# Attention maxima spread block-diagonally: one 512-column selection matmul per expert instead of four of 128

## What was changed

The copy of the turned maxima multiplies them with a mask `own`, which is 1 where the row of mx belongs to the token block. mxT grows from 128 to 4 x 128 columns, block-diagonal over the blocks. sel shrinks from eight patterns to two (one for each i of the pair). The selection is one matmul of 512 columns per expert, ahead of all score matmuls of this step.

```diff
-        sel = sb("sel", [P, 2 * NU, P], F32R)
+        sel = sb("sel", [P, 2, P], F32R)
-        mxT = [sb(f"mxT{k}", [P, P], F32R) for k in range(2)]
+        mxT = [sb(f"mxT{k}", [P, NU, P], F32R) for k in range(2)]
...
+            nc.vector.tensor_reduce(sums_of_pick[:, :], pick[:, :].rearrange("p (r b) -> p r b", r=2), AX.X, ALU.add)\
+              .then_inc(setup, 1)
+            nc.vector.tensor_reduce(own[:, :], pick[:, :].rearrange("p (r b) -> p b r", r=2), AX.X, ALU.add)\
+              .then_inc(setup, 1)
...
-                        read(t, nc.vector.tensor_copy(mxT[p % 2][:, :], bank[:, 1, 0:P]), use)
+                        read(t, nc.vector.tensor_tensor(
+                            mxT[p % 2][:, :, :],
+                            bank[:, 1, 0:P].rearrange("p (a q) -> p a q", a=1).to_broadcast([P, NU, P]),
+                            own[:, :].rearrange("p (b a) -> p b a", a=1).to_broadcast([P, NU, P]), ALU.mult), use)
...
                         m = mxT[i // 2 % 2]
+                        for e in range(E1):
+                            nc.tensor.matmul(S[:, e, :], sel[rows_of(e), i % 2, :],
+                                             m[rows_of(e), :, :].rearrange("p b q -> p (b q)"), start=True, stop=False)
                         for b in range(NU):
                             for e in range(E1):
-                                nc.tensor.matmul(S[:, e, tokens(b)], sel[rows_of(e), NU * (i % 2) + b, :],
-                                                 m[rows_of(e), :], start=True, stop=False)
-                            for e in range(E1):
                                 last = nc.tensor.matmul(S[:, e, tokens(b)], qkT[1][rows_of(e), i, tokens(b)],
-                                                        qkT[0][rows_of(e), i, tokens(b)], start=False, stop=True)
+                                                        qkT[0][rows_of(e), i, tokens(b)], start=False, stop=(b == NU - 1))
```

More of the change, by code:

```diff
@@ L1519, in attention @@
         pick = sb("pick", [P, 2 * NU])
-        sel = sb("sel", [P, 2 * NU, P], F32R)
+        sums_of_pick = sb("sums_of_pick", [P, 2])
+        own = sb("own", [P, NU])
+        sel = sb("sel", [P, 2, P], F32R)
         low = sb("low", [P, 1])
@@ L1592, in attention @@
         N_CONST = 13
-        SETUP = 21
+        SETUP = 23
         def written(eng, t, use):
@@ L1715, in _ @@
             dve.wait_ge(setup, 17)
-            nc.vector.tensor_copy(sel[:, :, :], pick[:, :].rearrange("p (k a) -> p k a", a=1)
-                                  .to_broadcast([P, 2 * NU, P])).then_inc(setup, 1)
+            nc.vector.tensor_reduce(sums_of_pick[:, :], pick[:, :].rearrange("p (r b) -> p r b", r=2), AX.X, ALU.add)\
+              .then_inc(setup, 1)
+            nc.vector.tensor_reduce(own[:, :], pick[:, :].rearrange("p (r b) -> p b r", r=2), AX.X, ALU.add)\
+              .then_inc(setup, 1)
+            dve.wait_ge(setup, 19)
+            nc.vector.tensor_copy(sel[:, :, :], sums_of_pick[:, :].rearrange("p (k a) -> p k a", a=1)
+                                  .to_broadcast([P, 2, P])).then_inc(setup, 1)
             dve.wait_ge(products, 1)
```

## What the kernel has to compute

```python
xc = xn.reshape(B, T, C, DC)                       # C = 4 chunks of 64
qkv = jnp.einsum('btcd,ekd->btcek', xc, qkv_w)     # E = 4 experts
qkv = qkv.reshape(B, T, C, E, 3, H, DH)            # H = 2 heads of 32
q, k, v = ...
attn = jnp.einsum('bcehtd,bcehsd->bcehts', q, k) * scale
attn = jax.nn.softmax(attn, axis=-1)
y = jnp.einsum('bcehts,bcehsd->bcehtd', attn, v)
y = jnp.einsum('btced,eod->btceo', y, proj_w) + proj_b
out = jnp.einsum('btceo,bte->btco', y, gate).reshape(B, T, D)
return residual + out @ out_w.T
```

## The kernel as it stood

| | |
|---|---|
| median of three runs | 5562.29 us |
| the profiled execution's own time | 5566.11 us |
| its span | 5564.3 us |
| TensorE matmul busy | 4849.6 us (87%) |
| VectorE busy | 2729.0 us (49%) |
| ScalarE busy | 1951.2 us (35%) |
| mean granted TensorE clock | 0.947 of full speed |
| VectorE maxima (L1818), 512 instructions | 601.1 us busy, 514.4 us idle before them |
| selection matmuls (L2007), 4096 | 331.8 us busy, 212.6 us idle before them |
| score matmuls (L2010), 8192 instructions | 386.8 us busy |

### Profiler output for the unedited kernel

One profiled execution on the slowest core, in us unless ns is written; L12 is line 12 of the kernel. 1 busy time (PEld: TensorE's weight loads), 2 busy tenths in 40 slices (PEclk: granted clock), 3 DMA queues, 4 the chain that ended last, 5 costly groups with the idle time before them and its releaser, 6 DMA issues. The chain is left out here.

```text
span 5564.3 us, 121964 instructions
## 1 busy us (share of the span) xinstructions
PE 4849.6 (87%) x49748; PEld 3694.4 (66%) x49748; DVE 2729.0 (49%) x5445; ACT 1951.2 (35%) x2675; POOL 1123.4 (20%) x1220
## 2 busy tenths in 40 slices
PE   6777786999999959999997888888888888888887
PEld 5666675888888848888885555555555555555554
DVE  4555653222222248778784444444544454445453
ACT  1111111111111125555553444444444444444443
POOL 2332332111111123444341111110111011101110
PEclk8888887999999979999998999999999999999999
DMA  3444332122112112212211000000000000000000
GB/s 75 66 66 66 66 68 79 54 60 63 57 58 51 35 60 65 66 57 64 64 60 34 10 15 16 17 13 17 13 17 17 14 13 17 14 17 13 17 13 13
DMA packets 200941, 222.60 MB, mean 40 GB/s; under 512 B 23696, under 2 KB 183440, under 8 KB 200528
## 3 DMA queue, kind: packets, MB, share of 16 engines
q1 hardware_dynamic: 182624, 178.46, 12.3%
q0 software_dynamic: 17920, 37.84, 2.8%
HBM read 128.10 MB, written 88.29 MB: 39 GB/s over the span
## 5 line engine op out<-in xcount | busy, mean ns | idle before, releaser
L1818 DVE TENSOR_REDUCE d_mx<-d_S 128x8 f32<-128x1024 f32 x512 | 601.1, 1216 | 514.4 <-PE d_S L1991 514.3
L1889 ACT ACTIVATE d_pt<-d_S 128x1024 f32<-128x1024 f32 x512 | 496.4, 1021 | 497.9 <-PE d_S L2010 497.9
L855 PE MATMUL b_yp<-b_w,b_mid 128*128 128x256 f32 x2560 | 562.1, 380 | 2.0 <-issue 1.4
L855 PEld LDWEIGHTS b_yp<-b_w,b_mid 128*128 128x128 f32 x2560 | 483.1, 190 | 74.6 <-issue 10.6
L2007 PE MATMUL d_S<-d_mxT,d_sel 32*128 32x128 f32 x4096 | 331.8, 313 | 212.6 <-DVE d_mx L1818 120.2
L1287 PE MATMUL c_yp<-c_w,c_hid 128*128 128x256 f32 x2048 | 464.9, 380 | 0.9 <-DVE c_x L1187 0.9
L1287 PEld LDWEIGHTS c_yp<-c_w,c_hid 128*128 128x128 f32 x2048 | 384.2, 190 | 65.2 <-issue 16.1
L2007 PEld LDWEIGHTS d_S<-d_mxT,d_sel 32*128 32x128 f32 x4096 | 207.5, 191 | 290.7 <-DVE d_mx L1818 186.2
L766 ACT ACTIVATE b_mid<-b_mp,b_b 128x512 f32<-128x512 f32 x160 | 110.3, 689 | 807.7 <-PE b_mp L129 807.7
L2010 PE MATMUL d_S<-d_qT,d_kT 32*128 32x128 f32 x8192 | 386.8, 304 | 0.0
L1991 PEld LDWEIGHTS d_S<-d_kT,d_qT 32*128 32x128 f32 x8192 | 252.4, 186 | 161.9 <-issue 128.1
(11 more groups left out here) (206 smaller groups left out, 9082.0 us busy)
## 6 DMA issues: line engine op xcount, KB each, us to landing
expert_rows<-b_y SPq DMA_DIRECT2D x40, 512.0 KB, 2.7
a_x<-in_x SPq DMA_DIRECT2D x32, 512.0 KB, 7.9
x_rows<-a_x SPq DMA_DIRECT2D x32, 512.0 KB, 6.9
x1n_rows<-a_x1n SPq DMA_DIRECT2D x32, 512.0 KB, 8.7
b_w<-in_ew SPq DMA_DIRECT2D x16, 1024.0 KB, 5.5
c_x<-x_rows SPq DMA_DIRECT2D x32, 512.0 KB, 3.9
x_rows<-c_x SPq DMA_DIRECT2D x32, 512.0 KB, 2.9
d_x<-x_rows SPq DMA_DIRECT2D x32, 512.0 KB, 3.8
```

The costliest lines, as they stand in the source:

```text
L855: last = nc.tensor.matmul(yp[g.u][t // 2][:, t % 2, :], mid[g.u][:, f, t * P:(t + 1) * P], w2[e.u][:, f, :], start=(f == 0), stop=(f == FT ...
L1818: nc.vector.tensor_reduce(m[:, 2 * k:2 * k + 2, NU * r:NU * r + NU], S[:, 2 * k:2 * k + 2, :].rearrange("p e (b s) -> p e b s", b=NU), AX. ...
L1889: nc.scalar.activation(pt[i % 2][:, 2 * k:2 * k + 2, :], S[:, 2 * k:2 * k + 2, :], ACT.Exp, scale=SCALE).then_inc(e_ok.sem, 1)
```

## Measured

Run time stayed within half a per cent, up by 0.27%.

The change makes the kernel slightly slower: 5583.56 us against 5566.75 us before (medians of twelve runs each), a ratio of 1.0027 with a 95% interval of 1.0017 to 1.0038. That is 15 to 17 us more, where 22 us less were forecast. The mean granted clock of TensorE was 0.940 to 0.944 of full speed in the twelve runs of the changed kernel; it was 0.947 in the profile before, and 0.945 to 0.951 in nineteen further runs of the kernel before.

What follows compares the result with a forecast made beforehand. TensorE, ScalarE and VectorE were taken to alternate in attention, so nearly all score time lies on the path. Saving 2.1 us less 1.4 gives 0.7 a group, 22 us over 32 groups: 5541 us, range 5520 to 5570.

Steps and rivals of the forecast that it cites:

- eight shorter scores: Attention stage, scores of a four-graph group: one 512-column selection per expert saves 0.26 us a score, 2.1 us a group.
- four wider copies: Attention stage, copies of the turned maxima: 0.69 us instead of 0.28, 0.41 more each, costing 1.4 us a group.
- 0.47 for the short selections: Short selection products within a score: they cost 0.12 us a block, 0.47 us a score, over plain products.
- a long set: 512-column selection products on separate row strips: they share the time of one, 0.21 us, as plain ones do.
- slack of 0.34 us: Fourth copy, beside the router products ending at 4002.82, copy at 4002.48: only 0.1 to 0.2 us is exposed.
- a score to start as the copy ends: At three of four copies in a group, the copy's whole 0.41 us extra lies on the path.
- The strongest case for a slower kernel: Long products on 32-row strips run at 0.12 us per 128 columns: scores save nothing, copies cost 1.4 us, about 5607 us.
- The 0.16: Whole kernel: the chance given to a result slower by over 0.2%; faster by over 0.2% had 0.68.

## Looking back

### Why the prediction was wrong

The forecast was 5541 us, from a sum of two terms for a group of four graphs: eight shorter scores, 2.1 us less, and four wider copies, 1.4 us more, so 0.7 us less in each of 32 groups. The kernel went from 5566.75 to 5583.56 us instead.

**The main cause is a third term that the sum did not have: the clock granted to TensorE.** The wider copy makes TensorE wait 1.81 us instead of 1.41 at two points of each group, and behind those waits the clock falls from 2.4 to 1.2 GHz in part of the groups (behind 11 of 30 waits at the one point, 5 at the other), which it did behind none of them before. Over the attention stage the time at 1.2 GHz went from 103.5 us in 22 stretches to 187.7 us in 45. Groups that escape it take 75.53 us after and 75.86 before, so the change is a gain of 0.33 us in such a group, some 10 us over 31 groups; the stage nevertheless became 18.4 us longer in the profiles, which leaves about 29 us to the clock. The step of the prediction that failed is this one: it priced the longer copies by their own length and put what a longer wait does to TensorE's clock at nothing, without a reason. What shows it is a run in which the changed kernel kept its copies and selections, and only three products that nobody reads were put into each of these two waits: it took 5542.99 us, a ratio of 0.9976 to the kernel before (0.9962 to 0.9991) where the change alone has 1.0027, and the groups at the full clock stayed at 75.5 us. Sixteen of the 45 stretches at 1.2 GHz had begun right behind these waits, and all sixteen were gone. The same products in the kernel before gave only 0.9987 (0.9976 to 0.9999); where that 0.1% comes from is not known, and without it some 21 of the 28 us that the filling brought the changed kernel are left. That it is the copy and not the shorter selection was shown with the four short selections put back beside the wide copy: the time rose to 1.0150 of that before, at a granted clock of 0.937 to 0.943, and 13 stretches at 1.2 GHz began right behind the first of the two waits.

The Trainium skill, on the page "TensorE: Matmul & The Clock Gate", in "HAM oscillation — how this bites in real kernels", describes waits between bursts of products after which the next burst starts at half rate, paid again at every turn of a loop; its example waits 3 to 5 us for a transfer. This trace agrees on what follows such a wait, with output products of 1.91 us behind it where the same four took 1.03 in an undisturbed group, and differs on the wait: 1.81 us were enough here, though not every time.

**The gain of the selection was oversized.** The prediction took 0.26 us a score: 0.47 for the short selections less 0.21 for a long set. The score shrank by 0.21 to 0.22, from 1.54 us to 1.33, both from its start to that of the next step. The 32 plain score instructions of the same shapes take 1.11 us by that measure:

```profile
4015.69 1.17 PE L1991 MATMUL d_S<-d_kT,d_qT 32*128 32x128 f32 x32
4016.80 0.64 PE L2021 MATMUL d_sums<-d_pt,d_ones 128*32 128x256 f32 x8
```

So the short selections added 0.43 us and the long ones add 0.22. The prediction priced the short ones a little too high, as it took a whole tail off the plain products (1.17 - 0.31 = 0.86 us) and then compared them with a distance between starts. The run with the long selection and the short copy, a kernel that leaves out the maxima of three of four token blocks, has groups of 74.14 us against 75.86, so 1.7 us a group where 2.1 was said.

**The cost of the copies was right, apart from the clock.** The copy went from 0.28 to 0.68 us (0.69 was taken). Between the kernel with the long selection and the short copy and the changed kernel a full-clock group grows from 74.14 to 75.53 us, the 1.4 us that was said, with about 0.2 us for the copy that stands beside the router products. The prediction's slack of 0.34 us there would have left 0.07 of the 0.41; it took 0.1 to 0.2 all the same, and in the kernel before the score indeed began at 4002.74, ahead of the router products' listed end at 4002.82. It also took a score to start as the copy ends at three of the four copies. That is so at one; at another the output products start then, and the third one's 0.4 us passes through a reduction that queues behind it (a wait of 0.64 us became 1.04). In a sentence on the page "VectorE: DVE Perf Modes", in the section on the TRN2 errata, the Trainium skill gives (N + 151) / 0.96 ns for an addition of two tensors in 32 bits, which, taken over to this multiplication out of PSUM, is an estimate of 691 ns at 512 elements; the median of the copies was 680 ns here.

**Why a small net gain could not carry it.** With both terms as measured the net is 0.33 us a group, 10 us in all or 0.2%, a difference of two parts that each move the kernel far more: the long selection with the short copy took 0.9854 of the time before, the short selections with the wide copy 1.0150. The strongest case for a slower kernel that the prediction named, long selections at the short ones' rate and 5607 us, was not what happened: the selection was fast, and the slower kernel came from a side that it did not consider. The 0.16 that it gave to a slower kernel was therefore not for this reason.

What stays open: eight more stretches at 1.2 GHz than before begin 56 to 66 us into a group, about the copy beside the router products. Nothing was put into TensorE's wait of 0.2 us there, so that this copy brings them is argued and not shown: the three kernels with the wide copy have 12 to 15 of them, the three with the short one 4 to 8. Nor was it tried to move the copies ahead of the reductions that they queue behind.

### What to carry to other kernels

Where the profile shows TensorE's clock falling now and then, a longer wait of TensorE can cost more than its own length: add to it what the products behind it take at the lower clock, and compare groups that ran wholly at the full clock to see the change without that. When a change shortens TensorE's work and lengthens the vector work that TensorE waits for, price the two by single runs of each half if you can, since a small difference between them is easily outweighed. (Here the two halves, 0.9854 and 1.0150, nearly cancel, and each is known only to 0.3%, so they warn of a tie and do not give its sign.) Products that nobody reads, placed inside a wait that another engine ends, test for this cause in one run: here they took the changed kernel from 1.0027 to 0.9976 of the time before.

### What the runs showed of the hardware

- A wait of 1.81 us was followed by a fall of the clock in 11 of 30 cases at one place, where a wait of 1.41 us at that place was followed by none, and one of 0.51 us behind 1.46 us of filling products by none. A wait of 1.41 us at another place, ending 40 us into a group of 85.1 us, did have a stretch at 1.2 GHz beginning 1.9 us behind it, so that length is not safe everywhere. Equal waits did and did not bring it (groups of 77.8 and 75.5 us in one profile).
- At that place the fall costs 2.2 to 2.3 us of a group. Over the stage, 61.5 us less at 1.2 GHz (187.7 to 126.2) came with 27.3 us less time, 0.44 us for each.
- Four selections of 512 columns in the rounded format on four strips of 32 rows hold back the next product by 0.34 us (4028.56 to 4028.90), so they overlap: one alone lasts about 0.5 us with its tail.
